# Adding and dividing the attention terms by turns, and an output stage that only splits and multiplies

**Profile.** The page is one execution under the profiler, slowest core; times in us unless marked ns, Lnnn a source line. Parts: engine busy times, 40 slices in busy tenths (PEclk is TensorE's granted clock), DMA queues, the critical chain, the costliest instruction groups (busy, mean ns, idle before and its releaser), DMA issues. The chain is left out here.

```text
span 2828.6 us, 55020 instructions
## 1 busy us (share of the span) xinstructions
PE 2717.0 (96%) x16084; PEld 2125.8 (75%) x16084; DVE 1645.0 (58%) x2825; ACT 1620.7 (57%) x2000; POOL 1493.1 (53%) x1087
## 2 busy tenths in 40 slices
PE   7999999978999999999999999999999986799999
PEld 5878888856777777777777777777777763588887
DVE  7771222276777776777777777767777756522221
ACT  3331222165888888888888888888888870111221
POOL 2450000035777777777777777777777776500000
PEclk9999999989999999999999999999999987799999
DMA  3110000054333333333333333333333336400000
GB/s 130 56 56 19 15 15 15 1 211 130 75 79 77 75 76 78 77 75 77 79 78 74 78 77 79 73 79 77 78 74 79 77 89 224 127 0 15 15 15 16
DMA packets 117141, 200.79 MB, mean 71 GB/s; under 512 B 30561, under 2 KB 48993, under 8 KB 116706
## 3 DMA queue, kind: packets, MB, share of 16 engines
q1 hardware_dynamic: 108786, 184.67, 25.1%
q10 hardware_dynamic: 8304, 15.47, 1.7%
HBM read 89.92 MB, written 41.94 MB: 47 GB/s over the span
## 5 line engine op out<-in xcount | busy, mean ns | idle before, releaser
L1144 POOL TENSOR_TENSOR PL<-PB,PH 128x1024 f16<-128x1024 f32 x512 | 1087.1, 2144 | 404.2 <-ACT PH L1241 401.2
L1265 DVE TENSOR_REDUCE MXS<-psum 128x2 f32<-128x512 f32 x1024 | 654.6, 679 | 2.7 <-PE psum L1168 2.7
L1241 ACT CAST PH<-PB 128x1024 f16<-128x1024 f32 x512 | 535.9, 1047 | 44.5 <-ACT PB L1238 0.4
L1238 ACT ACTIVATE PB<-psum 128x1024 f32<-128x1024 f32 x512 | 523.1, 1022 | 7.7 <-PE psum L1228 0.9
L50 PE MATMUL psum<-XAH,WRH 128*128 128x512 f32 x1024 | 405.4, 396 | 1.7 <-DVE VREST L766 1.4
L1228 PE MATMUL psum<-X,K 128*128 128x512 f32 x1024 | 407.1, 398 | 0.0
L1227 PE MATMUL psum<-X,K 89*128 89x512 f32 x1024 | 406.2, 397 | 0.0
L51 PE MATMUL psum<-XAH,WRL 128*128 128x512 f32 x1024 | 405.9, 396 | 0.0
L52 PE MATMUL psum<-XAL,WRH 128*128 128x512 f32 x1024 | 403.6, 394 | 0.0
L1168 PE MATMUL psum<-K,X 72*128 72x256 f32 x2048 | 374.5, 305 | 3.8 <-ACT X L1251 3.6
L483 ACT ACTIVATE SG<-psum 128x512 f32<-128x512 f32 x88 | 52.6, 598 | 515.4 <-PE psum L52 515.4
(11 more groups left out here) (141 smaller groups left out, 4273.6 us busy)
## 6 DMA issues: line engine op xcount, KB each, us to landing
X<-X SPq DMA_DIRECT2D x256, 256.0 KB, 2.9
RAW<-in_ffw SPq DMA_DIRECT2D x44, 384.0 KB, 3.1
WRAW<-in_wrope SPq DMA_DIRECT2D x64, 256.0 KB, 3.2
att<-OSB SPq DMA_DIRECT2D x512, 32.0 KB, 1.6
exq<-X SPq DMA_DIRECT2D x16, 512.0 KB, 4.1
exk<-X SPq DMA_DIRECT2D x16, 512.0 KB, 3.8
K<-exk SPq DMA_DIRECT2D x256, 32.0 KB
X<-exq SPq DMA_DIRECT2D x512, 8.0 KB
```

The lines of the kernel that those rows point to most:

```text
L1144: nc.gpsimd.tensor_tensor(PL[:, k % 2, half_at], PB[:, b, :], PH[:, k % 2, half_at], ALU.subtract).then_inc(m["p_low"], 1)
L1238: nc.scalar.activation(PB[:, b, :], ST[b], ACT.Exp, scale=SC).then_inc(m["exps"], 1)
L1241: nc.scalar.copy(PH[:, slot, 1024 * b:1024 * (b + 1)], PB[:, b, :]).then_inc(m["p_high"], 1)
L1265: nc.vector.tensor_reduce(MXS[:, (k - 1) % 2, 2 * j:2 * j + 2], MX[j % 2].rearrange("p (q n) -> p q n", q=2), AXX, ALU.max).then_inc(m["ma ...
```

**Old kernel.**

| what | value |
|---|---|
| time, median of 3 runs | 2825.31 us (2823.99 to 2827.84) |
| the profiled execution: its own time, its span | 2830.37 us, 2828.6 us |
| TensorE (PE) busy over the span | 96% |
| VectorE (DVE), ScalarE (ACT), GpSimd (POOL) busy | 58%, 57%, 53% |
| PE busy within 1200 to 1400 us (attention) | 200.00 of 200.00 us, granted clock 1.00 |
| PE busy within 2350 to 2400 us (output stage) | 33.62 of 50.00 us, granted clock 0.72 |
| DMA rate within 2350 to 2400 us | 204 GB/s |

**Reference program.**

```python
q_c = (c_q @ Wq_up).reshape(b, s, 128, 4);  q_r = (x @ Wq_rope).reshape(b, s, 128, 64)
k_c = (c_kv @ Wk_up).reshape(b, s, 128, 4); v_c = (c_kv @ Wv_up).reshape(b, s, 128, 4)
k_r = x @ Wk_rope
scores = (einsum('bqhd,bkhd->bhqk', q_c, k_c) + einsum('bqhd,bkd->bhqk', q_r, k_r)) / 68 ** 0.5
attn = softmax(scores)
out = einsum('bhqk,bkhd->bqhd', attn, v_c).reshape(b, s, 512) @ Wo     # added to x; a last FFN follows
```

**Change tried.** The rows of P.V are ordered feature by feature, with the three terms of a feature and its sum of P next to each other, and `att` is laid out so that one turn's sums (four heads) are read as 128 partitions of 4 KB. In each turn from the third on, the sums of the turn before are read back, VectorE inverts the sums of P, GpSimd adds the three terms and multiplies, and the quotient is stored to `att_n`. The output stage reads only `att_n`, splits it and multiplies, in an order that puts the first three quarters of the features of two token groups first. `Wo` is loaded and split (by VectorE) while the attention's pipeline drains, and the tokens' residual is loaded by SyncE.

```diff
-        att = nc.dram_tensor("att", (H, OR, TOK), F32).ap()
+        att = nc.dram_tensor("att", (TC, H, HD, NTERM, TS), F32).ap()      # TC = 8, NTERM = 4, TS = 256
+        att_n = nc.dram_tensor("att_n", (TC, H, HD, TS), F32).ap()
-        VA = sbuf(set_b, "VA", [P, NT, H, VR], BF16)
+        VA = sbuf(set_b, "VA", [P, NT, H * HD, NV], BF16)
+        terms = b_xn[:, :, :].rearrange("p a (b n) -> p (a b) n", n=TS)
+        PARTS = ([(g, c) for g in (0, 1) for c in range(DC - 1)] + [(g, DC - 1) for g in (0, 1)]
+                 + [(g, c) for g in range(2, G) for c in range(DC)])
+        AHEAD = DC - 1
+        def output_high(act, n):
...
+            nc.scalar.copy(ot(WH, XTH, g)[:, c, :], NUM[n % NN]).then_inc(sc["high"], 1)
+        def output_low(dve, n):
...
+            nc.vector.tensor_tensor(ot(WL, XTL, g)[:, c, :], NUM[n % NN], ot(WH, XTH, g)[:, c, :],
+                                    ALU.subtract).then_inc(sc["low"], 1)
+        def load_terms(sp, i):
+            for x in sums_out:
+                sp.wait_ge(x, i * (TURN // G * 64))
...
+            sp.dma_start(terms[:, :, :], att[:, bass.ds(i * 4 - 4, 4)].rearrange("c h d e n -> c (h d) (e n)")
+                         ).then_inc(o["terms_in"], 16)
+        def store_quotient(sp, i):
+            sp.wait_ge(o["quotient"], i - 1)
+            sp.dma_start(att_n[:, bass.ds(i * 4 - 8, 4)].rearrange("c h d n -> c (h d) n"), terms[:, 0, :]
+                         ).then_inc(o["settled"], 16)
+        def invert_terms(dve, i):
+            dve.wait_ge(o["terms_in"], i * 16 - 16)
+            nc.vector.reciprocal(terms[:, NV, :], terms[:, NV, :]).then_inc(o["recip"], 1)
+        def add_terms(pool, i, n):
...
+            nc.gpsimd.tensor_tensor(terms[:, 0, :], terms[:, 0, :], terms[:, n, :],
+                                    ALU.add).then_inc(o["sum" if n == 1 else "total"], 1)
+        def divide_terms(pool, i):
...
+            nc.gpsimd.tensor_tensor(terms[:, 0, :], terms[:, 0, :], terms[:, NV, :],
+                                    ALU.mult).then_inc(o["quotient"], 1)
         def sync_step(sp, i, k):
...
+            if tail(i, k, 0):
+                sp.wait_ge(m["q_ps"], UNITS)
+                sp.dma_start(WOR[:, :], wo).then_inc(o["wo_in"], 16)
+            if tail(i, k, 2):
+                sp.wait_ge(m["vst"], UNITS)
+                for n in range(2 * AHEAD):
+                    load_num(sp, n)
+            if k == 6 and settled_turn(i):
+                store_quotient(sp, i)
+            if k == 7 and (not isinstance(i, int) or 1 <= i < TURNS):
+                load_terms(sp, i)
         def pool_step(pool, i, k):
...
+            if settled_turn(i):
+                if k in (1, 2):
+                    add_terms(pool, i, k)
+                elif k == 3:
+                    divide_terms(pool, i)
         def act_step(act, i, k):
...
+            if tail(i, k, 4):
+                for n in range(AHEAD):
+                    output_high(act, n)
         def dve_step(dve, i, k):
...
+            if k == 1 and settled_turn(i):
+                invert_terms(dve, i)
+            if tail(i, k, 2):
+                for c in range(DC):
+                    split_output_weight(dve, c)
+            if tail(i, k, 3):
+                for n in range(AHEAD):
+                    output_low(dve, n)
             def _(sp):                                                     # the output block
+                load_terms(sp, TURNS)
+                load_pieces(sp, sc, ctodo, craw_in, 0, 2)
+                for g in range(G):
+                    sp.dma_start(X[:, GT * g:GT * (g + 1), :], x_mid[...]).then_inc(cx_in[g], 16)
+                    if g == 0:
+                        store_quotient(sp, TURNS + 1)
+                        sp.wait_ge(o["settled"], 16 * TURNS)
+                        for n in range(2 * AHEAD, 2 * AHEAD + 4):
+                            load_num(sp, n)
+                for n in range(2 * AHEAD + 4, len(PARTS)):
+                    load_num(sp, n)
+                load_pieces(sp, sc, ctodo, craw_in, 2, None)
             def _(pe):
+                for n, (g, c) in enumerate(PARTS):
+                    if g == G - 1:
+                        break
+                    pe.wait_ge(sc["low"], n + 1)
+                    for t in range(GT):
...
+                        last = part(g, t, c)
             def _(dve):
+                output_low(dve, AHEAD)
+                invert_terms(dve, TURNS + 1)
+                for n in range(AHEAD + 1, 2 * DC):
+                    output_low(dve, n)
+                for n in range(2 * DC, 4 * DC):
+                    add_projection(*divmod(n - 2 * DC, DC))
+                    output_low(dve, n)
```

More of the change, by code:

```diff
@@ L33 @@
 WD_AT = HH_AT + 2 * GW
+WOR_AT = 3 * 2048 + G * 2 * GW + G * S
+TC = 8
+TS = TOK // TC
 H = 128
@@ L44 @@
 LIFT = math.log(16.0) / SC
+NTERM = NV + 1
 EPS = 1e-5
@@ L92, in build @@
         RAW = sbuf(set_a, "RAW", [P, 2, CW // 2], F32)
-        gap = sbuf(set_a, "gap", [P, D], F32)
+        sbuf(set_a, "gap", [P, D], F32)
         setup = ExitStack()
@@ L156, in build @@
         late = ExitStack()
-        sbuf(late, "l_skip", [P, HH_AT], F32)
-        EXTRA = sbuf(late, "EXTRA", [P, 2, NV - 1, D], F32)
+        sbuf(late, "l_skip", [P, WOR_AT], F32)
+        WOR = sbuf(late, "WOR", [P, DC * D], F32)
+        sbuf(late, "l_skip2", [P, HH_AT - WOR_AT - DC * D], F32)
+        HNUM = sbuf(late, "HNUM", [P, 4, D], F32)
         late.close()
@@ L166, in build @@
         b_upl = tuple(X2[:, n // 2, n % 2, :] for n in (4, 5, 6))
-        spread = b_xn[:, 1, :].rearrange("p (c n) -> p c n", c=DC)
+        terms = b_xn[:, :, :].rearrange("p a (b n) -> p (a b) n", n=TS)
         b_cq, b_ckv = WRH[:, 1, :], WRL[:, 1, :]
@@ L702, in project_pool @@
             pool.wait_ge(m["vst_init"], 1)
-            nc.gpsimd.memset(VST[:, :, :, VR:VR + 1], 1.0).then_inc(m["vst_init"], 1)
+            nc.gpsimd.memset(VST[:, :, :, 0:OR], 1.0).then_inc(m["vst_init"], 1)
             for g in range(2, G):
@@ L711, in values_low @@
             for n in range(GT * g, GT * (g + 1)):
-                rest = VREST[:, n % 4, :].rearrange("p (h d) -> p h d", d=HD)
+                rest = VREST[:, n % 4, :]
                 pool.wait_ge(sp1["v_rest"], n + 1)
-                nc.gpsimd.tensor_scalar(VA[:, n, :, HD:2 * HD], rest, 1.0, 1.0, ALU.mult,
+                nc.gpsimd.tensor_scalar(VA[:, n, :, 1], rest, 1.0, 1.0, ALU.mult,
                                         ALU.mult).then_inc(sp1["v_mid"], 1)
                 pool.wait_ge(sp1["v_mid"], n + 1)
-                nc.gpsimd.tensor_tensor(VA[:, n, :, 2 * HD:VR], rest, VA[:, n, :, HD:2 * HD],
+                nc.gpsimd.tensor_tensor(VA[:, n, :, 2], rest, VA[:, n, :, 1],
                                         ALU.subtract).then_inc(sp1["v_low"], 1)
@@ L765, in values_rest @@
                     dve.wait_ge(sp1["v_low"], n - 3)
-                nc.vector.tensor_tensor(VREST[:, t, :].rearrange("p (h d) -> p h d", d=HD),
-                                        ex_bank(NEX + t).rearrange("p (h d) -> p h d", d=HD),
-                                        VA[:, n, :, 0:HD], ALU.subtract).then_inc(sp1["v_rest"], 1)
+                nc.vector.tensor_tensor(VREST[:, t, :], ex_bank(NEX + t), VA[:, n, :, 0],
+                                        ALU.subtract).then_inc(sp1["v_rest"], 1)
             x_moments(1)
@@ L889, in project_act @@
                     act.wait_ge(sp1["ex_ps"], NOUT * g + NEX + t + 1)
-                    nc.scalar.copy(VA[:, GT * g + t, :, 0:HD],
-                                   ex_bank(NEX + t).rearrange("p (h d) -> p h d", d=HD)).then_inc(sp1["v_high"], 1)
+                    nc.scalar.copy(VA[:, GT * g + t, :, 0], ex_bank(NEX + t)).then_inc(sp1["v_high"], 1)
                 if g + 1 < G:
@@ L982, in build @@
         wo_cols = [(0, PW), (PW, 2 * PW), (2 * PW, DC * D)]
[L983 to L997, removed]
-            if g >= 2:
[L999 to L1048, removed]
+        ctodo = [p for i in range(NI) for p in pieces(i)]
@@ new lines, in build @@
+        NUM = tuple(XN[:, n, :] for n in range(2)) + tuple(HNUM[:, n, :] for n in range(4))
+        NN = len(NUM)
+        PARTS = ([(g, c) for g in (0, 1) for c in range(DC - 1)] + [(g, DC - 1) for g in (0, 1)]
+                 + [(g, c) for g in range(2, G) for c in range(DC)])
+        AHEAD = DC - 1
+        o = dict((n, sem("o_" + n)) for n in ("terms_in", "recip", "sum", "total", "quotient", "settled", "wo_in",
+                                             "wo_high", "wo_low"))
+        num_in = [sem(f"o_num_in{n}") for n in range(NN)]
@@ new lines, in ot, with load_num @@
+        def ot(W, Z, g):
+            return Z[:, :, :] if g % 2 == 0 else half(W, 1).rearrange("p (c n) -> p c n", c=DC)
+        def load_num(eng, n):
+            g, c = PARTS[n]
+            if n >= NN:
+                eng.wait_ge(sc["low"], n - NN + 1)
```

(204 more changed lines are left out.)

**Predicted.** The prediction took TensorE, busy without a gap, to bound the attention and a serial chain most of the output stage: 2825 us, less 63 in the output stage, plus 20 in the attention, gives 2782 us, range 2758 to 2806.

**After the run.** The edit cost 1.2% of the run time.

The changed kernel took 2859.41 us (median of 4 runs, 2856.8 to 2862.3) against 2825.47 us, a ratio of 1.0118 (95% interval 1.0103 to 1.0133): 34 us slower, where 2782 us had been forecast. The profiled executions have spans of 2856.9 and 2828.6 us.

| stretch, us | before | after | difference |
|---|---|---|---|
| up to the first query product | 653.7 | 656.8 | +3.1 |
| attention, first to last query product | 1650.2 | 1736.5 | +86.3 |
| drain and output stage, to the FFN's first product | 152.7 | 93.2 | -59.5 |
| the FFN, to the end | 372.0 | 370.4 | -1.6 |

A forecast was written before the change was run, and what follows sets the result against it.

The forecast's parts named there:

- the two added transfers per turn should fit: In each attention turn, the read of the sums and the store of the quotients were claimed to fit, without a cost.
- strongest way to the other side: Attention: the 512 KB read, queued ahead of other transfers, holds TensorE 2 us a turn, 62 us, about 2844 us; slower 0.04.
- The inversion: Attention: inverting 256 columns on VectorE takes 1.67 us against 1.0 us of slack before the maxima; 0.65 us a turn, 20 us.
- The output stage: Output stage up to the FFN's first product: about 62 us in place of 125, a gain of 63 us.
- four terms: Output stage: 3 us more drain, 45 us products, about 8 us low clock and late parts, 5 us transposes and splits.
- six of the 16 parts split when the stage begins: Output stage: six of the sixteen parts, and Wo, were claimed to wait already split at its start; no separate size.
- VectorE's splits of `Wo` beside the drain: Drain: VectorE's splits run beside it while GpSimd, with two small adds more, ends it; some 3 us more of drain.
- 8 us for low clock and late parts: Output stage: TensorE's lower clock, and the last quarter of features read, divided, stored and read again, cost about 8 us.
- GpSimd's three small operations: In each attention turn, GpSimd's three small operations were claimed to fit, without a cost.

**Why the prediction was wrong.**

**The main cause.** The kernel became 34 us slower because the attention lost 86.3 us, more than the 59.5 us that the output stage gained, and most of that loss comes from the new read of 512 KB in each turn. With its 16 rows for each of eight token blocks, it ran on about eight of the 16 DMA engines (with the read moved half a turn, so that it ran alone, a DMA share of 0.53 to 0.57; in the changed kernel at most some eight of its packets under way at a time). It took about 6 us there (an estimate from its packets; the last turn's read took 8.20 us in the chain of waits), and made the next unit's small loads of X, queued behind it, late. TensorE, which has no slack in the attention (1646 of 1650 us busy before), waited 44.1 us for them in 29 turns, and its granted clock fell to 0.50 (the lower of its two levels, 1.2 GHz) at some of the waits. With the same read and the store of the quotients reordered so that 16 rows of features stand outermost, and nothing else changed, the share was 0.99, these waits were 0.2 us and the kernel took 2792.2 us, 1.2% less than the kernel before. With the read cut to 256 bytes a row (which leaves most of the terms out) and the store left as it was, it took 2795.6 us, so the store is not the cause.

The Trainium skill, in "DMA: Bandwidth & Descriptors", section "Rules for kernel authors", says that an outermost dimension smaller than 16 "confines the whole DMA to at most c engines", c being its size, and advises a multiple of 16 there. The shares of 0.53 to 0.57 with eight outermost and 0.99 with sixteen agree with that.

**The failed step: "the two added transfers per turn should fit".** The prediction put these transfers, the read of the sums and the store of the quotients, at nothing, and gave no reason. The read did not fit: its waits alone were 44.1 us, and with the lower clock it cost some 64 us (the attention got that much shorter when read and store were reordered). The mean DMA share of about one third in the attention before (0.32 from 1200 to 1400 us) doesn't show that. A mean over 16 engines hides that a transfer may use half of them, and it says nothing of order: the last load of X was needed 1.8 us after its issue (measured with the read cut to 256 bytes a row), which leaves no time to stand behind rows of 4 KB.

The prediction's strongest way to the other side, in which the read queued ahead of the next loads holds TensorE up by 2 us in every turn, 62 us in all, named the right transfer and nearly the right size (the waits were 1.5 us a turn, up to 2.9, and the clock added to them). A slower kernel was given a chance of 0.04. That way has the loads wait for their place in the queue; what held them was the half of the engines that the read ran on. With the same place in the queue and the read on all 16 engines, the waits were 0.2 us; when ScalarE's queue issued the read in place of SyncE's, the waits for X grew to 90.2 us.

**What the drop of the clock added was in no term.** From 700 us to the end of the attention, the changed kernel has seven stretches at a granted clock of 0.50, some 31 us in all, each at a wait of 1.5 to 2.95 us; other waits of that length (2.56 us, ended at 1423.96) were followed by products at full clock. With read and store reordered the clock is 1.00 in three windows of 200 us of the attention. The attention got 64.2 us shorter by the reordering, of which 43.9 are the waits for X. Of the remaining 20, an estimate by subtraction, TensorE's busy time on the same products makes up 18.2 (1675.4 against 1657.2 us); that the lower clock is most of it is likely, since 31 us at half speed cost up to 15 us (an estimate), but no run shows it apart.

**The inversion was sized about rightly.** Forecast were 1.67 us for each inversion of a turn's sums of P on VectorE, and 0.65 us of TensorE's time in a turn, all at the maxima, 20 us in all. It took 1.737 us, and TensorE waited 13.9 us at the maxima products and 9.3 us at P.V, a place that the forecast had not. With the read and the store reordered the attention still takes 22.1 us more than before the change (1672.3 to 1650.2). With the inversion cut to 8 columns, the read left as it was, 16.2 us came back in the attention.

**The output stage was sized rightly as a whole.** Forecast was a gain of 63 us from taking additions, divisions and reads out of it; drain and output stage together went from 152.7 to 93.2 us, a gain of 59.5, and to 87.7 with the reads reordered. Its parts came out less exactly. The forecast's four terms add up to 61 us and not to 62. It had six of the 16 parts split when the stage begins, but the kernel reads six ahead and splits three. It put VectorE's splits of `Wo` beside the drain, but there the last P.V waited 8.21 us for VectorE, which was splitting `Wo`. It had 8 us for low clock and late parts; TensorE stood idle for 6.33 us ahead of the last token group's products, and the chain of waits there has 8.20 us for the last turn's read, on its eight engines, and 12.67 us until a later part of `att_n` lands.

**GpSimd's three small operations did fit, as forecast.** Its additions and its multiplication take 0.73 us each, and no wait of TensorE for GpSimd appears within the turns.

The sum as measured: 3.1 us ahead of the attention, 86.3 us in it, 59.5 us less behind it, 1.6 us less in the FFN: 28.3 us more in the profiled executions (34 us by the medians).

**What to carry to other kernels.**

Before adding a large transfer to a loop, read its access pattern's outermost dimension and look at the DMA share while a transfer of that form runs alone: a plateau near one half was, here, the sign that half of the engines carried it, and the small loads behind it waited for that half. In a loop whose bottleneck engine is never idle, ask of each transfer how long after its issue it is needed; the mean DMA share doesn't answer that. Another issuing queue need not help: here the read still met the loads on the same engines, and the waits grew.

**What the runs showed that was not expected.**

Issuing the same read from ScalarE's queue made the kernel 3% slower still (2945.0 us), with waits for X of 90.2 us. The Trainium skill, in "DMA: Bandwidth & Descriptors", section "Issuing engines are not separate DMA queues", says that transfers of all issuing engines run on the same 16 DMA engines and interleave; this run is in line with that, with the caution that ScalarE also issued the read later in the step.

SyncE may be late without harm: with the read cut to 256 bytes a row, its last load of the next unit was issued 4.70 us behind the step's first products, as late as in the changed kernel (4.67 us), and TensorE didn't wait.

With ScalarE issuing the read, a wait of 2.83 us in the attention was followed by products of 0.43 us in place of 0.23 for about 5 us, so that this wait cost TensorE roughly twice its length (an estimate).
